# The last batch's shared expert steps put into TensorE's expert loop, with their tokens gathered by GpSimd

**Trace summary.** How to read it: one execution, slowest core, us unless ns; L and a number is a source line. 1 busy time by engine, 2 the same in 40 slices (tenths; PEclk the granted TensorE clock), 3 DMA queues, 4 the chain that set the end, 5 groups by cost and what they waited for, 6 DMA issues and landing times.

```text
span 624.9 us, 10040 instructions
## 1 busy us (share of the span) xinstructions
PE 546.7 (87%) x3804; PEld 478.4 (77%) x3804; DVE 423.5 (68%) x761; ACT 295.8 (47%) x459; POOL 141.2 (23%) x150
## 2 busy tenths in 40 slices
PE   3457448999999999999968999999999999999691
PEld 3434435988798888988858899999999999999481
DVE  3798885997899756476824766656666665653387
ACT  2094454467418642534225566555566655561010
POOL 2341410131022100110043222223322220027550
PEclk9658769999999999999979999999999999999887
DMA  7910103012001130002091667777766776726755
GB/s 270 376 55 17 34 17 120 2 34 108 28 3 35 50 110 2 1 9 106 3 364 47 206 207 231 243 257 251 236 223 207 243 253 230 249 91 184 217 175 196
DMA packets 45379, 88.86 MB, mean 142 GB/s; under 512 B 4240, under 2 KB 24720, under 8 KB 44320
## 3 DMA queue, kind: packets, MB, share of 16 engines
q1 hardware_dynamic: 40224, 71.61, 33.4%
q0 software_dynamic: 5120, 16.78, 8.8%
HBM read 71.60 MB, written 16.78 MB: 141 GB/s over the span
## 4 chain that ended last, share of the span: by engine, by line
PE 70%; DVE 15%; ACT 6%; another core or an unknown queue 3%; DMA 2%; issue 2%; POOL 1%; SPq 0%; DVEq 0%; ACTq 0%; POOLq 0%
PE ps_gu L1688 13%; PE ps_gu L1689 12%; PE ps_gu L1690 12%; PE ps_d L1688 7%; PE ps_d L1689 6%; PE ps_d L1690 6%; PE ps_a L1907 3%; PE ps_d L1709 2%; PE ps_a L1772 2%; PE ps_a L1709 2%; DVE x_step_a L1090 2%; DVE x_max_a L1089 1%; DVE xn L1102 1%; DMA tg<-in_g_ffn 1%
## 5 line engine op out<-in xcount | busy, mean ns | idle before, releaser
L1688 PE MATMUL ps_gu<-ex_xhi,w_hi 128*128 128x256 f32 (+1 forms) x480 | 137.8, 287 | 2.1 <-DVE w_lo L1293 1.3
L1689 PE MATMUL ps_gu<-ex_xlo,w_hi 128*128 128x256 f32 (+1 forms) x480 | 135.7, 283 | 2.3 <-issue 2.3
L1690 PE MATMUL ps_gu<-ex_xhi,w_lo 128*128 128x256 f32 (+1 forms) x480 | 135.5, 282 | 1.8 <-issue 1.8
L1688 PEld LDWEIGHTS ps_gu<-ex_xhi,w_hi 128*128 128x128 f32 (+1 forms) x480 | 86.9, 181 | 7.0 <-issue 5.8
L1690 PEld LDWEIGHTS ps_gu<-ex_xhi,w_lo 128*128 128x128 f32 (+1 forms) x480 | 87.0, 181 | 4.2 <-issue 4.2
L1689 PEld LDWEIGHTS ps_gu<-ex_xlo,w_hi 128*128 128x128 f32 (+1 forms) x480 | 86.8, 181 | 3.1 <-issue 1.8
L1688 PE MATMUL ps_gu<-xt_hi,sw_hi 128*128 128x256 f32 x264 | 78.9, 299 | 1.5 <-DVE sh_hid L1266 1.5
L1689 PE MATMUL ps_gu<-xt_lo,sw_hi 128*128 128x256 f32 x264 | 74.4, 282 | 0.0
L1690 PE MATMUL ps_gu<-xt_hi,sw_lo 128*128 128x256 f32 x264 | 74.4, 282 | 0.0
L1293 DVE TENSOR_TENSOR w_lo<-raw_gu,w_hi 128x1408 fp32r<-128x1408 f32 x36 | 58.1, 1617 | 0.0
L908 ACT ACTIVATE ex_silu<-ps_gu 128x256 f32<-128x256 f32 (+1 forms) x60 | 22.5, 376 | 72.8 <-PE ps_gu L1690 31.4
(11 more groups left out here) (210 smaller groups left out, 1114.6 us busy)
## 6 DMA issues: line engine op xcount, KB each, us to landing
raw_gu<-in_L_ffn_w_gate SPq DMA_DIRECT2D x16, 704.0 KB
raw_gu<-in_L_ffn_w_up SPq DMA_DIRECT2D x16, 704.0 KB
raw_d<-in_L_ffn_w_down SPq DMA_DIRECT2D x16, 512.0 KB
expert_out_scratch<-eo SPq DMA_DIRECT2D x16, 512.0 KB
w<-in_fside_BxS2xS SPq DMA_DIRECT2D x4, 1024.0 KB, 5.2
x2n_scratch<-y SPq DMA_DIRECT2D x4, 1024.0 KB, 3.9
out<-x SPq DMA_DIRECT2D x8, 512.0 KB
x<-in_x SPq DMA_DIRECT2D x1, 3072.0 KB, 16.6
```

The costliest lines, as they stand in the source:

```text
L1688: pe.matmul(dst, a_hi, b_hi, start=start, stop=False)
L1689: pe.matmul(dst, a_hi, b_lo, start=False, stop=False)
L1690: return pe.matmul(dst, a_lo, b_hi, start=False, stop=stop)
```

**Starting point.**

| | us |
|---|---|
| time, median of 3 (lowest to highest) | 627.68 (626.8 to 628.63) |
| profiled execution, its own time | 626.59 |
| span of its profile | 624.9 |
| TensorE (PE) busy | 546.7, 87% |
| VectorE (DVE) busy | 423.5, 68% |
| ScalarE (ACT) busy | 295.8, 47% |
| GpSimd (POOL) busy | 141.2, 23% |

**Task.**

```python
x = x + jnp.tanh(g_xattn[0]) * _L0_xattn_ref(_layernorm(x, axis=-1), fside_BxS2xS2_0, ctx_1024)
x = x + jnp.tanh(g_ffn[0]) * _L0_ffn_ref(_layernorm(x, axis=-1), ...)
# _L0_ffn_ref: 16 routed experts (256 slots each, inner width 352), each token goes to 2 of them,
g = jax.nn.silu(jnp.einsum('ech,ehi->eci', buf, w_gate))
u = jnp.einsum('ech,ehi->eci', buf, w_up)
expert_out = jnp.einsum('eci,eih->ech', g * u, w_down)
gathered = expert_out[sorted_e, pos]
# and a shared expert of inner width 704 for every token
sh = jnp.einsum('ti,ih->th', jax.nn.silu(x @ ws_gate) * (x @ ws_up), ws_down)
return (y + sh).reshape(B, S, H)
```

**Modification.** TensorE's loop runs to the last but one of the 20 steps, and the last step follows it. To fit the loop, a step's weights are always those in the buffer of its own parity: step E and E+2 use the first half of the shared weights, E+1 and E+3 the second, and the tokens are the batch's halves 0, 1, 1, 0. So tokens are fetched, transposed and split anew in E+2 and E+3 (before, these steps used again the tokens of E and E+1). The token rows of all four steps come by GpSimd's indirect gather, with row numbers made by iota, instead of two plain DMAs of the SP queue. The semaphores of the weights are raised by more at step E+1, since E+2 and E+3 use the same weights. GpSimd copies the slot columns of all batches at once. The adds of batch 0's rows come one hidden product earlier.

```diff
+    NE = E + 4
+    def own_half(e):
+        return 0 if e in (E, E + 3) else 1
...
-            def load_tokens(e, q):
-                sp.wait_ge(ex_xt, e - 1)
-                j = slice((e - E) * HALF, (e - E + 1) * HALF)
-                sp.dma_start(xg[q][:], x2n_v[B - 1][:, j, :]).then_inc(xf_in[q], 16)
...
+            for e in range(E, NE):
+                pool.iota(own_rows[:, :, e - E], [[1, HALF]], base=(B - 1) * T + own_half(e) * HALF, channel_multiplier=J,
+                          allow_small_or_imprecise_dtypes=True).then_inc(const_ready, 1)
...
-            with pool.Fori(0, E // 2 - 2) as r:
+            with pool.Fori(0, NE // 2 - 2) as r:
                 step(2 * r + 1, 1)
                 step(2 * r + 2, 0)
-            step(E - 3, 1)
+            step(NE - 3, 1)
             pool.wait_ge(routed, 1)
+            pool.tensor_copy(slot_col[:].rearrange("p b j n -> p b n j"), slots[:]).then_inc(slot_cols, 1)
+            pool.wait_ge(slot_cols, 1)
+            pool.sem_inc(cols_staged, 1)
             pool.wait_ge(eo_out[0], 16 * (E // 2))
             pool.wait_ge(eo_out[1], 16 * (E // 2))
             def gather_rows(b, k):
-                pool.tensor_copy(slot_col[:, b % 2].rearrange("p j n -> p n j"), slots[:, b]).then_inc(slot_cols, 1)
-                pool.wait_ge(slot_cols, b + 1)
-                pool.sem_inc(cols_staged, 1)
                 for j in range(J):
                     for n in range(2):
                         pool.indirect_dma_start(got[k][:, j, n, :], None, eo_dram,
-                                                bass.IndirectOffsetOnAxis(slot_col[:, b % 2, j, n:n + 1], 0)
+                                                bass.IndirectOffsetOnAxis(slot_col[:, b, j, n:n + 1], 0)
                                                 ).then_inc(got_in[k][j // 2], 16)
...
@@ ScalarE, steps E+1 to E+3
-                for m in range(M):
-                    hidden(e, e % 2, m, False)
+                hidden(e, e % 2, 0, False)
+                hidden(e, e % 2, 1, False)
+                if e + 1 < NE:
+                    tokens(e + 1, (e + 1) % 2)
+                hidden(e, e % 2, 2, False)
...
@@ VectorE, steps E+1 to E+3
             hidden(E + 1, 1, 1)
+            tokens(E + 2, 0)
             hidden(E + 1, 1, 2)
+            add_rows(0, 0)
             hidden(E + 2, 0, 0)
             shared_rows(E + 1)
-            add_rows(0, 0)
+            add_rows(0, 1)
             hidden(E + 2, 0, 1)
-            add_rows(0, 1)
+            tokens(E + 3, 1)
             hidden(E + 2, 0, 2)
...
@@ TensorE
-            with pe.Fori(1, E // 2 - 1) as r:
+            with pe.Fori(1, NE // 2 - 1) as r:
                 step(2 * r + 1, r, 1)
                 step(2 * r + 2, r + 1, 0)
-            step(E - 1, E // 2 - 1, 1)
-            for e in range(E, NE):
-                q, w = e % 2, weights_of(e)
-                up(e, q, 0, w=w)
-                down(e - 1, 1 - q, 2, w=weights_of(e - 1))
-                up(e, q, 1, w=w)
-                down(e, q, 0, w=w)
-                if e == E:
-                    turn_tokens(e + 1, E // 2, 1)
-                up(e, q, 2, w=w)
-                down(e, q, 1, w=w)
-            down(NE - 1, 1, 2, w=NW - 1)
+            step(NE - 1, NE // 2 - 1, 1, last=True)
+            down(NE - 1, 1, 2)
```

More of the change, by code:

```diff
@@ L81, in flamingo_block @@
     powers = place(cur, "powers", [P, 2, J])
-    ln_eps = place(cur, "ln_eps", [P, J])
-    zeros = place(cur, "zeros", [P, J])
+    norm_const = place(cur, "norm_const", [P, 2, J])
+    ln_eps, zeros = norm_const[:, 0, :], norm_const[:, 1, :]
     after_wait = place(cur, "after_wait", [P, 1])
@@ L88, in flamingo_block @@
     slots = place(cur, "slots", [P, B, 2, J], U32)
-    slot_col = place(cur, "slot_col", [P, 2, J, 2], U32)
-    idx = place(cur, "idx", [P, HALF, E], U32)
+    slot_col = place(cur, "slot_col", [P, B, J, 2], U32)
+    idx = place(cur, "idx", [P, HALF, NE], U32)
+    own_rows = place(cur, "own_rows", [P, HALF, NE - E])
     idx_col = place(cur, "idx_col", [P, 2, HALF], U32)
@@ L193, in flamingo_block @@
     CHUNKS = MS * HALVES
-    NE, NW = E + 4, E + 2
-    def weights_of(e):
-        return e if e < E else E + (e - E) // 2
     def unit_a(b, u):
@@ L252, in flamingo_block @@
         xg_in = [sem("xg_in0"), sem("xg_in1")]
-        xf_in = [sem("xf_in0"), sem("xf_in1")]
         eo_out = [sem("eo_out0"), sem("eo_out1")]
@@ L383, in _ @@
             load_shared(E, 0)
-            load_tokens(E, 0)
             store_eo(E - 3, 1)
@@ L387, in _ @@
             load_shared(E + 1, 1)
-            load_tokens(E + 1, 1)
             store_eo(E - 2, 0)
@@ L404, in _ @@
             pool.memset(powers[:, 1, :], -0.5).then_inc(const_ready, 1)
-            pool.memset(ln_eps[:], LN_EPS).then_inc(const_ready, 1)
-            pool.memset(zeros[:], 0.0).then_inc(const_ready, 1)
+            pool.memset(ln_eps, LN_EPS).then_inc(const_ready, 1)
+            pool.memset(zeros, 0.0).then_inc(const_ready, 1)
             pool.iota(slot_no[:], [[1, CAP]], base=0, channel_multiplier=0,
@@ L414, in _ @@
                           allow_small_or_imprecise_dtypes=True).then_inc(const_ready, 1)
-            pool.wait_ge(const_ready, 11)
+            for e in range(E, NE):
+                pool.iota(own_rows[:, :, e - E], [[1, HALF]], base=(B - 1) * T + own_half(e) * HALF, channel_multiplier=J,
+                          allow_small_or_imprecise_dtypes=True).then_inc(const_ready, 1)
+            pool.wait_ge(const_ready, 15)
             pool.affine_select(out=ident[:], in_=ident[:], compare_op=ALU.not_equal, fill=1.0, base=0,
@@ L424, in norm @@
             def norm(b, done, mean, var, var_eps, rstd, mean_rstd, shift):
-                pool.tensor_tensor(var_eps, var, ln_eps[:], ALU.add).then_inc(done, 1)
+                pool.tensor_tensor(var_eps, var, ln_eps, ALU.add).then_inc(done, 1)
                 pool.wait_ge(done, 4 * b + 1)
@@ L431, in norm @@
                 pool.wait_ge(done, 4 * b + 3)
-                pool.tensor_tensor(shift, zeros[:], mean_rstd, ALU.subtract).then_inc(done, 1)
+                pool.tensor_tensor(shift, zeros, mean_rstd, ALU.subtract).then_inc(done, 1)
             def norm_a(a):
@@ L504, in _ @@
             pool.wait_ge(x2n_out, 16 * B)
-            pool.wait_ge(idx_ready, 1)
+            pool.wait_ge(idx_ready, 2)
             gather(0, 0)
@@ L537, in _ @@
             gather_rows(1, 1)
-            pool.wait_ge(ex_wlo, 2 * NW)
-            pool.wait_ge(ex_wdlo, NW)
+            pool.wait_ge(ex_wlo, 2 * E + 4)
+            pool.wait_ge(ex_wdlo, E + 2)
             pool.wait_ge(got_in[0][0], 16 * J)
@@ L714, in weights_gu @@
                 act.wait_ge(raw_in[q], 32 if isinstance(e, int) and e == 0 else 64 * k + 64)
-                act.activation(w_hi[q][:], raw_gu[q][:], ACT.Copy).then_inc(ex_whi, 1)
+                act.activation(w_hi[q][:], raw_gu[q][:], ACT.Copy).then_inc(ex_whi, 3 if isinstance(e, int) and e == E + 1 else 1)
             def weights_d(e, q):
@@ L1255, in index @@
                 link(dve.tensor_reduce(r_tmp[:, 0, 0:HALF], r_table[:].rearrange("p h n e -> p h e n"), AX.X, ALU.add))
-                dve.tensor_copy(idx[:], r_tmp[:, 0, 0:HALF]).then_inc(idx_ready, 1)
+                dve.tensor_copy(idx[:, :, 0:E], r_tmp[:, 0, 0:HALF]).then_inc(idx_ready, 1)
+                dve.tensor_copy(idx[:, :, E:NE], own_rows[:]).then_inc(idx_ready, 1)
             def shared_hid(b, h, m):
@@ L1292, in weights_gu @@
                         dve.wait_ge(full_b, unit_b(B - 1, B_X2T + C - 1) + 1)
+                shared_twice = isinstance(e, int) and e == E + 1 and g == 1
                 dve.tensor_tensor(w_lo[q][:, g], raw_gu[q][:, g], w_hi[q][:, g].bitcast(F32),
-                                  ALU.subtract).then_inc(ex_wlo, 1)
+                                  ALU.subtract).then_inc(ex_wlo, 5 if shared_twice else 1)
             def weights_d(e, q):
@@ L1302, in weights_d @@
                 dve.tensor_tensor(wd_lo[q][0:k, M - 1, :], raw_d[q][0:k, M - 1, :], wd_hi[q][0:k, M - 1, :].bitcast(F32),
-                                  ALU.subtract).then_inc(ex_wdlo, 1)
+                                  ALU.subtract).then_inc(ex_wdlo, 3 if isinstance(e, int) and e == E + 1 else 1)
             def tokens(e, q):
@@ L1633, in shared_rows @@
                 for h in range(HALF):
-                    j = e % 2 * HALF + h
+                    j = own_half(e) * HALF + h
                     last = dve.scalar_tensor_tensor(out=x2[:, B - 1, j, :], in0=ps_d[:, 2 * (e % 2) + h, :], scalar=tg[:, 1:2],
@@ L1897, in turn_tokens @@
             def turn_tokens(e, k, q):
[L1898 to L1901, removed]
+                pe.wait_ge(xg_in[q], 32 * k + 32)
                 if isinstance(e, int) and e == 0:
@@ L2205, in _, with up @@
             shared_down(2, 1, 5, 1)
-            def up(e, q, m, first=False, w=None):
+            def up(e, q, m, first=False):
                 n, k = M * e + m, ROWS[m]
```

(18 more changed lines are left out.)

**Outcome.** The edit cost 1.4% of the run time.

The changed kernel takes 637.42 us (median of 7 runs, 635.83 to 639.19) against 628.4 us for the kernel before (8 runs, 626.8 to 629.91): a ratio of 1.0142, 95% interval 1.0124 to 1.0161. It is slower by about 9 us.

What follows compares the result with a forecast made beforehand. The prediction held the last four steps bound by late straight-line code during GpSimd's row gathers, not TensorE's arithmetic. 627.7 less 9.5 us of gap gave about 618 us, range 611 to 632.

Steps and rivals of the forecast that it cites:

- What bounds the stretch: Last four steps, shared experts of the last batch: not bound by TensorE's arithmetic, busy 5.69 and 7.84 of 10 us.
- The reading of the gap as code that arrives late: TensorE and ScalarE, 580 to 600 us: straight-line code comes late while GpSimd's row gathers fill the DMA engines.
- The loop's passes show no such gaps.: Evidence for late code: TensorE's looped passes lack the gaps seen in the straight-line last steps; no size given.
- TensorE's code in the loop: Code for steps E to E+2 now lies in the loop, so these steps should run undisturbed at 13.6 us each.
- The sum: Undisturbed 13.6 us steps put E+3's first hidden product at 591.7 instead of 601.21; the end moves with it, 9.5 us.
- The added transposes and conversions, taken as part of the 13.6 us: Last steps: added transposes, about 1 us a step, and token conversions already count within the 13.6 us step.
- The single slot copy and the earlier adds, taken as free: Slot copy saves about 1 us a batch off the path; last gathers should land before the moved adds need them.
- The way to slower, 634 us: Step E+2: DMA engines full until about 602 us, not 592; ScalarE's late code resumes it ten us later; slower 0.32.

**Why the prediction was wrong.**

The prediction was 618 us, from 627.7; the changed kernel takes 637.4. The main cause of the measured 1.4% loss: while GpSimd issues 24 indirect row gathers without a break, TensorE falls back. Its results reach the other engines up to 17 us late, and its matmuls start one in 0.7 us or more instead of one in 0.12. This goes on until the third batch has landed or nearly so. The change left this gap in place and lengthened it: counted from TensorE's transposes in step E+1, the first row gather came 5 us later, the gap began 6.7 us earlier and ended 4.4 us later. The number that shows the cause: the changed kernel with two breaks of under 4 us in the gathers took 625.5 us, without them 637.4. With the gathers held back until TensorE's last up-projection was done, TensorE ended at 604.6 instead of 627.9 us.

Point by point:

- **What bounds the stretch.** The prediction said that it was not TensorE's arithmetic from 580 to 600 us. Right: with no gather beside it TensorE filled these windows (75 matmuls each).
- **The reading of the gap as code that arrives late. This is the step that failed.** It was inferred from idle time that no engine's work ended. The trace of the changed kernel has the gap though TensorE's code was in the loop, and no instruction transfer from 578 to 598 us. With TensorE's steps as straight-line code again, the gap ended at the same moment, 598.96 us against 598.69, and no instruction transfer landed from 570 to 601 us. The trace of the kernel before says the same: no instruction transfer from 581 to 602 us, with the waiting silu started at 592.45. The Trainium skill, page "Runtime: NRT & Kernel Launch", section "Instruction fetch mechanics", says that code is refilled in blocks of 16 KiB over a queue of its own. The page of the profile agrees: queue 8 carries 20 instruction packets of 0.33 MB together, 23 before. What the gaps have in common is GpSimd's unbroken gathers: without them, or with two breaks in them, there is no gap.
- **"The loop's passes show no such gaps."** True of the rows, and wrong as evidence. No row gather ran beside these passes, only the token gathers, two a step. The traffic there was no lighter: from 395 to 511 us of the changed kernel the DMA engines moved 238 GB/s at a share of 0.73, and TensorE was busy throughout. What distinguished the last steps was what GpSimd did, not where TensorE's code stood.
- **TensorE's code in the loop.** As straight-line code, all else left as changed, the kernel took 643.0 us instead of 637.4. The move itself thus brought some 4 to 6 us, by two intervals that just overlap, and not by closing the gap. Why is open.
- **The sum.** A step of 13.6 us with its transposes was right: with the gathers held back, the transposes of two steps start 13.6 us apart, and the first silu of E+3 comes 27.1 us behind that of E+1. The sum then took back 9.5 us of gap, which the change did not touch, and the gap grew instead. With the gathers held back, TensorE needs 47.2 us from the transposes of step E+1 to its end; the changed kernel, from 557.4 to 627.9 us, needed 70.5, so it lost 23.3 us. For the kernel before, 47.2 us less two groups of transposes (1.0 us each) from 555.6 us gives 600.8, and it ended at 613.6. By that estimate it lost 12.8 us. In the two profiled executions the gap is thus 10.5 us longer, and the transposes add 2. Of the 14.3 us between these two executions about 9 are the change.
- **The added transposes and conversions, taken as part of the 13.6 us.** Right without gathers, mis-sized beside them. Two kernels with plain token DMAs, which differ in the repeated transposes, the conversions and the order of halves, took 639.9 and 632.9 us: 7.0 us. I argue that the new hand-over from TensorE to ScalarE to VectorE and back can fall into the gap, where each hand-over waits. In three of the other kernels ScalarE was idle for 2.9 to 5.1 us ahead of the new conversion of E+2's tokens, but in the changed kernel's own trace for 0.96 us only, at 572.12 us. So this is not shown.
- **The single slot copy and the earlier adds, taken as free.** Wrong on the kernel before, where they alone cost 0.6% (632.9 us against 629.7). With the old copies and adds put back, the changed kernel gained nothing (639.65 us).
- **The way to slower, 634 us.** Its picture of engines that resume only when the gathers are done was right, and near in size (637.4). Its reason, ScalarE's code, was not, and it also had the pause before the last batch vanish: that pause was 9.5 us in the profile, since the adds of batch 0 came late too.

What stays open is the path on which gathers hold TensorE up, and what moved the front of the gap. The DMA engines were not full (0.60 to 0.75 of their time in the gap). The Trainium skill, page "SBUF — State Buffer", section "Who interferes with whom", says that a DMA never contends with a compute engine. This case's traces differ in effect: the long gathers and TensorE do meet somewhere, at a price of 23.3 us. Whether that is in SBUF or elsewhere, no run here shows.

**What to carry to other kernels.**

Idle time that no instruction of the profile ends is not yet late code: look first whether an instruction transfer lies in it, then what other engine began or stopped at its edges. When a long row of GpSimd's indirect DMAs runs beside dense matmuls, compare when a matmul is recorded with when its reader starts; if they drift apart, break the row into batches that wait for their own landing. Here two such waits, which look like pure delay, took the changed kernel from 637.4 to 625.5 us, more than the 9 us that the change had cost. They were not tried on the kernel before, so no run says whether the change would pay with breaks in both.

**What the runs showed of the hardware.**

- A finished group of matmuls was seen by its reader 17 us after its last record. In five of the six kernels with this gap the waiting silu started 2.9 to 5.0 us after the last of the 24 gathers was issued.
- TensorE's granted clock fell to 0.50 (the level of 1.2 GHz) only after its matmuls had thinned out (0.68 in 580 to 590 us, 0.50 in 590 to 600), and in the two runs without the gap it was 1.00 throughout 570 to 600 us. The clock follows the gap and is not its cause: right behind the gap, at the low clock still, matmuls start one in 0.21 us, and in the gap one in 0.7 us or more.
- Added one after another to the kernel before (629.7 us), the parts of the change gave: slot copy and earlier adds 632.9 us; repeated transposes, conversions and the new order of halves 639.9; GpSimd's token gathers 643.0; TensorE's steps in the loop 637.4. The last was measured in another comparison. In another order the parts have other prices: with the old copies and adds put back into the changed kernel, the 3.2 us that these cost on the kernel before did not come back.
